# Score operands of a chain of cross-attention layers: stacked hi and lo heads against plain hi and lo tiles

**Profile.** How to read it: one execution, slowest core, us unless ns; L and a number is a source line. 1 busy time by engine, 2 the same in 40 slices (tenths; PEclk the granted TensorE clock), 3 DMA queues, 4 the chain that set the end, 5 groups by cost and what they waited for, 6 DMA issues and landing times.

```text
span 243.5 us, 4368 instructions; the slowest of 8 cores (239.5 to 243.5 us)
## 1 busy us (share of the span) xinstructions
PE 224.6 (92%) x1494; PEld 199.2 (82%) x1494; DVE 178.7 (73%) x496; ACT 153.5 (63%) x396; POOL 73.3 (30%) x50
## 2 busy tenths in 40 slices
PE   5499899979999899999799999999799789999994
PEld 4358799869999899899699998788689688998892
DVE  1556798977698657878978765688978457988972
ACT  2345599555676448969468557379647458855750
POOL 1023425721564030139817350027351500000000
PEclk9999999979999999999999999999958999999999
DMA  5899889943112554003723302000000000000000
GB/s 106 237 307 296 250 236 322 301 154 86 57 32 86 156 211 153 4 0 89 178 80 81 94 1 86 3 0 4 0 0 0 4 0 0 3 0 0 4 0 20
DMA packets 10597, 22.17 MB, mean 91 GB/s; under 512 B 880, under 2 KB 6880, under 8 KB 10192
## 3 DMA queue, kind: packets, MB, share of 16 engines
q1 hardware_dynamic: 10576, 21.90, 30.8%
HBM read 21.78 MB, written 0.11 MB: 90 GB/s over the span
## 4 chain that ended last, share of the span: by engine, by line
PE 67%; DVE 16%; ACT 6%; issue 4%; DMA 3%; SPq 1%; POOL 1%; DVEq 0%; ACTq 0%
PE bank L355 40%; PE bank L480 8%; PE bank L522 4%; PE bank L401 4%; PE bank L365 3%; DVE probs L746 3%; DMA wk_raw<-in_wk 3%; PE bank L463 3%; DVE pT_lo L673 3%; PE bank L465 3%; DVE kT L673 3%; PE bank L497 1%; DVE probs L736 1%; ACT wk_hi L544 1%; ACT pT_hi L544 1%
## 5 line engine op out<-in xcount | busy, mean ns | idle before, releaser
L355 PE MATMUL bank<-wv_hi,ctxT_hi 128*125 128x256 f32 (+1 forms) x144 | 44.8, 311 | 1.2 <-DVE kT L673 1.1
L355 PE MATMUL bank<-wv_lo,ctxT_hi 128*125 128x256 f32 (+1 forms) x144 | 41.8, 291 | 0.0
L355 PE MATMUL bank<-wv_hi,ctxT_lo 128*125 128x256 f32 (+1 forms) x144 | 41.8, 290 | 0.0
L595 ACT ACTIVATE probs<-probs,neg_max 112x375 f32<-112x375 f32 x64 | 38.3, 604 | 4.1 <-DVE neg_max L736 3.9
L673 DVE TENSOR_TENSOR kT<-bank,kT 64x376 fp32r<-64x376 f32 x48 | 26.3, 547 | 19.5 <-ACT kT L544 19.0
L853 POOL TENSOR_TENSOR wv_lo<-wv_raw,wv_hi 128x1024 fp32r<-128x1024 f32 (+2 forms) x12 | 28.8, 2399 | 36.6 <-ACT wv_hi L544 36.6
L853 POOL TENSOR_TENSOR wk_lo<-wk_raw,wk_hi 128x1024 fp32r<-128x1024 f32 (+1 forms) x12 | 28.4, 2367 | 30.1 <-ACT wk_hi L544 30.1
L544 ACT ACTIVATE kT<-bank 64x376 fp32r<-64x376 f32 x48 | 22.9, 477 | 22.6 <-PE bank L355 19.0
L544 ACT ACTIVATE pT_hi<-bank 125x336 fp32r<-125x336 f32 x64 | 25.5, 447 | 13.5 <-PE bank L480 13.4
L355 PE MATMUL bank<-ctxT_hi,wk_hi 128*128 128x376 f32 x92 | 32.7, 355 | 0.0
L673 DVE TENSOR_TENSOR pT_lo<-bank,pT_hi 125x336 fp32r<-125x336 f32 x64 | 29.5, 502 | 3.5 <-ACT pT_hi L544 3.3
(11 more groups left out here) (94 smaller groups left out, 466.8 us busy)
## 6 DMA issues: line engine op xcount, KB each, us to landing
wv_raw<-in_wv SPq DMA_DIRECT2D x11, 512.0 KB, 5.2
wk_raw<-in_wk SPq DMA_DIRECT2D x11, 512.0 KB, 5.8
wo<-in_wo SPq DMA_DIRECT2D x3, 1024.0 KB, 14.4
x_wq<-in_wq SPq DMA_DIRECT2D x2, 1024.0 KB, 10.5
wk_raw<-in_wk SPq DMA_DIRECT2D x3, 256.0 KB, 8.0
x_wq<-in_wq SPq DMA_DIRECT2D x1, 768.0 KB, 12.0
ctx_raw<-in_ctxT SPq DMA_DIRECT2D x2, 376.0 KB, 6.8
wv_raw<-in_wv_wide SPq DMA_DIRECT2D x1, 640.0 KB, 5.0
```

The costliest lines, as they stand in the source:

```text
L355: last = nc.tensor.matmul(dst, lhs(a, c), rhs(b, c), start=(i == 0), stop=(i == total - 1))
L595: nc.scalar.activation(probs[:, n % HELD, e, :], probs[:, n % HELD, e, :], ACT.Exp, bias=neg_max[:, n % HELD, e:e + 1], scale=-1.0, accum_ ...
```

**Old kernel.**

- time, median of 3 runs: 244.69 us (244.55 to 245.34)
- profiled execution, slowest core: span 243.5 us (cores 239.5 to 243.5); the page gives no other time for it
- TensorE (PE) matmuls busy: 224.6 us, 92%
- TensorE weight loads (PEld) busy: 199.2 us, 82%
- VectorE (DVE) busy: 178.7 us, 73%
- ScalarE (ACT) busy: 153.5 us, 63%
- GpSimd (POOL) busy: 73.3 us, 30%
- chain that ended last, by engine: PE 67%, DVE 16%, ACT 6%, issue 4%, DMA 3%
- keys: 48 copies on ScalarE (L544); 48 subtractions on VectorE (L673): 22.9 us; 26.3 us
- queries: 24 copies q_hi<-bank and 24 q_hi<-q_hi on ScalarE (L544); 24 subtractions on VectorE (L676): 8.4 us and 9.2 us; 9.3 us
- TensorE busy from 0 to 26 us: 18.92 us
- granted TensorE clock of the cores: 0.963 to 0.985

**Task.**

```python
q = hidden_states @ Wq
k = encoder_hidden_states @ Wk
v = encoder_hidden_states @ Wv
q = q.reshape(B, HW, HEADS, HEAD_DIM).transpose(0, 2, 1, 3)
k = k.reshape(B, T, HEADS, HEAD_DIM).transpose(0, 2, 1, 3)
v = v.reshape(B, T, HEADS, HEAD_DIM).transpose(0, 2, 1, 3)
scale = HEAD_DIM ** (-0.5)
logits = jnp.einsum('bhqd,bhkd->bhqk', q, k) * scale
...
logits = logits + col_bias[None, None, :, :]
probs = jax.nn.softmax(logits, axis=-1)
out = jnp.einsum('bhqk,bhkd->bhqd', probs, v)
out = out.transpose(0, 2, 1, 3).reshape(B, HW, HEADS * HEAD_DIM)
out = out @ Wo + bo
out = out + residual
```

**Modification.** The two heads of a pair stand in the two halves of the partitions of one hi tile and one lo tile, for keys and for queries alike. ScalarE copies a piece of keys or of queries once, over 128 partitions, and VectorE subtracts once. A pair's scores are three passes (hi*hi, hi*lo, lo*hi), each of two 64-row matmuls, one for each head, in different halves of the array. The extra semaphores of the heads go. Beside that, the tile of the value weights becomes one tile for each of its two buffers, and the result rows of layers 2 and 3 share tiles with layers 0 and 1.

```diff
-        kT = sb("kT", [P, RING, 2, 2, TP], F32R)
+        kT = split("kT", [P, RING, 2, TP])
...
-        q_hi = sb("q_hi", [P, QUARTERS, 2, 2, S], F32R)
-        q_lo = sb("q_lo", [P, QUARTERS, 2, S], F32R)
+        qT = split("qT", [P, QUARTERS, 2, S])
...
-        x_after = [sb(f"x_after{i}", [S, C]) for i in range(4)]
+        x_after = [sb(f"x_after{i}", [S, C]) for i in range(2)] * 2
...
-        wv_raw = sb("wv_raw", [P, 2, CTC, VW])
+        wv_raw = [sb(f"wv_raw{i}", [P, CTC, w]) for i, w in enumerate((QW, VW))]
...
# scores, TensorE
-                    pe.wait_ge(sems["act_q"], 2 * u + 2)
-
-                    for e in range(2):
-                        nc.tensor.matmul(ps_s[e][0:S, 0:TP], q_hi[:, u % QUARTERS, p, e, :], kT[:, u % RING, p, e, :], start=True, stop=False)
-                    for e in range(2):
-                        last = nc.tensor.matmul(ps_s[e][0:S, 0:TP], q_lo[half(e), u % QUARTERS, p, :], kT[half(e), u % RING, p, e, :],
-                                                start=False, stop=True)
+                    for a, b in PASSES:
+                        for e in range(2):
+                            last = nc.tensor.matmul(ps_s[e][0:S, 0:TP], qT[a][half(e), u % QUARTERS, p, :], kT[b][half(e), u % RING, p, :],
+                                                    start=(a == b), stop=(a == LO))
...
# a piece, ScalarE
-                    for e in range(2):
-                        copy(kT[half(e), u % RING, p, e, :], src[half(e), 0:TP]).then_inc(sems["act_head"], 1)
-                    return
+                    last = copy(kT[HI][:, u % RING, p, :], src[:, 0:TP])
...
-                    for e in range(2):
-                        copy(q_hi[half(e), which[1], :, e], chunks(src[half(e)], 2, S), -SCALE).then_inc(sems["act_head"], 1)
-
-                    for e in range(2):
-                        act.wait_ge(sems["act_head"], HEADS_SPLIT[m] - 1 + e)
-                        copy(q_hi[half(1 - e), which[1], :, e], q_hi[half(e), which[1], :, e].bitcast(F32)).then_inc(sems["act_q"], 1)
-                    return
+                    last = copy(qT[HI][:, which[1]], chunks(src, 2, S), -SCALE)
...
# a piece, VectorE
-                    for e in range(2):
-                        dve.wait_ge(sems["act_head"], HEADS_SPLIT[m] - 1 + e)
-                        last = low(kT[half(1 - e), u % RING, p, e, :], src[half(e), 0:TP], kT[half(e), u % RING, p, e, :])
+                    last = low(kT[LO][:, u % RING, p, :], src[:, 0:TP], kT[HI][:, u % RING, p, :])
...
-                    for e in range(2):
-                        dve.wait_ge(sems["act_head"], HEADS_SPLIT[m] - 1 + e)
-                        last = low_scaled(q_lo[half(e), which[1]], chunks(src[half(e)], 2, S), -SCALE, q_hi[half(e), which[1], :, e])
+                    last = low_scaled(qT[LO][:, which[1]], chunks(src, 2, S), -SCALE, qT[HI][:, which[1]])
```

More of the change, by code:

```diff
@@ L160 @@
 RINGED = [m for m, piece in enumerate(PIECES) if piece not in SCORES_BANK]
-HEADS_SPLIT = np.cumsum([2 * (piece[0] in ("keys", "queries")) for piece in PIECES]).tolist()
-SPLITS = np.cumsum([piece[0] in ("values", "keys2", "queries2") for piece in PIECES]).tolist()
+SPLITS = np.cumsum([piece[0] != "turn" for piece in PIECES]).tolist()
 AT = {step: i for i, step in enumerate(ORDER)}
@@ L195, in program @@
         wk_raw = sb("wk_raw", [P, 2, CTC, QW])
-        wv_raw = sb("wv_raw", [P, 2, CTC, VW])
+        wv_raw = [sb(f"wv_raw{i}", [P, CTC, w]) for i, w in enumerate((QW, VW))]
         wk = split("wk", [P, 2, CTC, QW])
-        wv = split("wv", [P, 2, CTC, VW])
+        wv = [[sb(f"wv_{part}{i}", [P, CTC, w], F32R) for i, w in enumerate((QW, VW))] for part in ("hi", "lo")]
         x_wq = sb("x_wq", [P, 2, CC, S + INNER])
@@ L243, in program @@
         v2 = sb("v2", [TK, TCH, KV_HEADS, GROUP_ROWS], F32R)
-        qT2 = [q_hi[:, 0].rearrange("p i e s -> p (i e) s"), q_lo[:, 0:2].rearrange("p q i s -> p (q i) s")]
+        qT2 = [part[:, 0:2].rearrange("p q i s -> p (q i) s") for part in qT]
         bank = [ctx.enter_context(nc.psum_tensor(f"bank{i}", [P, 512], F32)) for i in range(8)]
@@ L252, in program @@
             pe_p pe_s pe_t pe_pv pe_wo
-            act_ctx act_wk act_wv act_wk2 act_p act_head act_q act_exp act_t act_o act_root
+            act_ctx act_wk act_wv act_wk2 act_p act_exp act_t act_o act_root
             dve_ctx dve_p dve_wv dve_max dve_inv dve_norm dve_t dve_o dve_acc dve_step dve_table dve_ms dve_xn
@@ L304, in unit_weights @@
                 if u == V2_UNIT:
-                    sp.dma_start(wv_raw[:, u % 2], io["wv_wide"]).then_inc(sems[f"dma_wv{u % 2}"], 16)
+                    sp.dma_start(wv_raw[u % 2][:], io["wv_wide"]).then_inc(sems[f"dma_wv{u % 2}"], 16)
                 else:
-                    sp.dma_start(wv_raw[:, u % 2, :, 0:QW], io["wv"][u]).then_inc(sems[f"dma_wv{u % 2}"], 16)
+                    sp.dma_start(wv_raw[u % 2][:, :, 0:QW], io["wv"][u]).then_inc(sems[f"dma_wv{u % 2}"], 16)
             def layer_weights(i):
@@ L326, in _ @@
                 sp.dma_start(wk_raw[:, 0, part], io["wk"][0][:, part]).then_inc(sems[f"dma_ctx{i}"], 16)
-            sp.dma_start(wv_raw[:, 0, :, 0:QW], io["wv"][0]).then_inc(sems["dma_wv0"], 16)
+            sp.dma_start(wv_raw[0][:], io["wv"][0]).then_inc(sems["dma_wv0"], 16)
             sp.dma_start(wq[:, 0, :, first_quarter:], io["wq"][0][:, :, first_quarter:]).then_inc(sems["dma_wq0"], 16)
@@ L381, in values @@
                 return three(dst[0:TK, 0:width], lambda a, c: ctxT[a][:, c, t * TK:(t + 1) * TK],
-                             lambda a, c: wv[a][:, u % 2, c, 0:width], CTC)
+                             lambda a, c: wv[a][u % 2][:, c, 0:width], CTC)
             def warm_up(count):
@@ L557, in split_values_weights @@
                 width = values_width(u)
-                copy(wv[HI][:, u % 2, :, 0:width], wv_raw[:, u % 2, :, 0:width]).then_inc(sems["act_wv"], 1)
+                copy(wv[HI][u % 2][:, :, 0:width], wv_raw[u % 2][:, :, 0:width]).then_inc(sems["act_wv"], 1)
             def piece(m):
@@ L704, in piece @@
                     last = nc.vector.tensor_copy(xT(which[0]), chunks(src, CC, S))
-                elif kind not in ("keys", "queries"):
+                else:
                     dve.wait_ge(sems["act_p"], SPLITS[m])
@@ L794, in split_first_weights @@
                 part = slice(CTC // 2, CTC)
-                low(wv[LO][:, 0, part, 0:QW], wv_raw[:, 0, part, 0:QW], wv[HI][:, 0, part, 0:QW]).then_inc(sems["dve_wv"], 1)
+                low(wv[LO][0][:, part], wv_raw[0][:, part], wv[HI][0][:, part]).then_inc(sems["dve_wv"], 1)
             def tokens_and_masks():
@@ L868, in values_weights @@
                 width = slice(0, values_width(u))
-                low(wv[LO][:, u % 2, chunks, width], wv_raw[:, u % 2, chunks, width], wv[HI][:, u % 2, chunks, width]).then_inc(sems["pool_wv"], 1)
+                low(wv[LO][u % 2][:, chunks, width], wv_raw[u % 2][:, chunks, width], wv[HI][u % 2][:, chunks, width]).then_inc(sems["pool_wv"], 1)
             def scale_probs(n):
```

**After the run.** Run time went down by 3.3%.

The kernel takes 236.43 us after the change, against 244.62 us before: the ratio is 0.9666 (95% interval 0.963 to 0.9702), so it is 8.2 us faster. The profiled execution took 236.59 us and spans 234.5 us on its slowest core. The forecast was 241.8 us, with a range of 238.8 to 245.4: the direction was right, the size was not.

The account below looks back on a forecast made before the run. The prediction took TensorE, busy 224.6 of 243.5 us, to bound the kernel. Score form +2.4, direct waits -2.3, other VectorE results -2 and opening -1 summed to -2.9 us: 241.8 us, range 238.8 to 245.4.

Parts of the forecast that it names:

- the limit that was put on the gain: Whole kernel: lighter ScalarE and VectorE can give back only TensorE's 18.9 us of idle time, 7.1 in the first 26 us.
- The form of the scores: Score blocks on TensorE: three side-by-side half-height pairs take 0.88 us against 0.78, in 24 pairs of heads, +2.4 us.
- entering the narrow tiles: Start of each score block on TensorE: changing to half-height tiles may cost 0.1 us, by estimate.
- The queries: TensorE's direct waits for q_lo, 1.0 us, and q_hi, 0.7 us, counted within 2.8 us of waits, of which 2.3 taken.
- The keys: Key copies and subtractions halved: TensorE's 1.1 us direct wait, and 2 us of waits for VectorE's other results, shrink.
- the direct wait for the keys' subtraction: TensorE waiting directly for VectorE's key subtraction: 1.1 us, within 2.8 us of direct waits, of which 2.3 taken.
- what else hung on VectorE's queue: TensorE's waits for other VectorE results, queued with the key subtractions: 2 us expected back.
- The opening: Before the first scores, where keys and queries pass through ScalarE and VectorE: 1 us expected back.
- The rival: Score blocks: 64-row pairs keep 0.35 us each, +6.5 us, 5.3 us back, about 246 us; chance of slower 0.18.

**Why the forecast had the direction right and the size wrong.**

The main cause of the measured gain, from 244.62 to 236.43 us, is one instruction on VectorE for each pair of heads: the second subtraction of the keys (0.55 us, 24 times), which the change does away with. With it alone put back into the changed kernel, the time went from 236.43 to 242.24 us; by the ratios to the kernel before (0.9881 against 0.9666) that is 5.3 of the 8.2 us. Most of it is in layer 2, through one wait of TensorE and a fall of its clock behind that wait. The queries' extra copies and subtractions account for 1.7 us. The cause of the last 0.7 us is open.

- **Direction: right, but the limit that was put on the gain was not one.** The forecast said that TensorE bounds the kernel and that its 18.9 us of idle time is all that a lighter ScalarE and VectorE can give back. Idle time fell from 18.9 to 14.0 us of the span; the other 4.1 of the 9.0 us that the span lost came out of TensorE's busy time. In layer 2 the same 274 matmuls were busy for 38.4 us instead of 41.1, at a granted clock of 1.00 instead of 0.92.
- **The form of the scores, three passes of half-height pairs, forecast at +2.4 us: wrong, it costs nothing.** The forecast took the 0.26 us from one pair's start to the next in layer 2 for the cost of each of three pairs, added 0.1 us for entering the narrow tiles, for which it had no row, and set that against the 0.78 us of before. After, the pairs take 0.27, 0.17 and 0.27 us: 0.26 us was the cost of a pair at either end of a run of pairs, and one in the middle costs what one full-height matmul does. Entering the narrow tiles does cost about 0.1 us, but the kernel before paid it too, inside its 0.78 us. From the last matmul ahead of a block to the first behind it the two forms take 0.90 and 0.92 us. With the other engines' work put back, the changed kernel was 0.29% (0.7 us) under the kernel before; the moved tiles, tried alone, did nothing (ratio 1.0). The Trainium skill, in TensorEngine Tiling (Array Packing), section Key Properties, says that a change of the tiling mode drains TensorE while tiles of one mode work in parallel; the 0.27 and 0.17 us agree.
- **The queries: right.** TensorE's waits for q_lo (1.0 us) and q_hi (0.7 us) were to go, and fell to 0.2 us and nothing. With the queries' work put back 1.7 us came back, 1.3 us of it in these two waits (0.8 and 0.7 us).
- **The keys, at most 3.9 of the forecast's 5.3 us of savings (1.4 us are the queries'): wrong, too small.** The forecast counted the direct wait for the keys' subtraction (1.1 us), put what else hung on VectorE's queue at 2 us by guess, and said nothing of the clock; keys and queries together were to bring 1 us more in the opening. Measured were 5.3 to 5.5 us. The direct wait brought nothing, as 0.4 us of it stayed and a wait of 0.8 us for the values came up behind it. The waits for other results of VectorE were worth more: 1.7 us ahead of transposes in layer 2, 0.5 us for that layer's queries and 1.0 us ahead of output matmuls are gone from the trace. In layer 2 two things multiplied the keys' work.
  - *The order against GpSimd.* Two key subtractions, 1.11 us, put VectorE's next multiplication behind the start of a 2.39 us subtraction on GpSimd, and it took 2.26 us; with one subtraction of 0.55 us it began 0.30 us ahead of that start and took 0.55 us. With only the second subtraction put back it took 2.36 us. So it is on all eight cores: in every kernel that subtracts the keys twice one multiplication in layer 2 takes 2.25 to 2.36 us, and in those that subtract them once none takes over 0.85 us. The Trainium skill, in SBUF — State Buffer, section Who interferes with whom, says that of GpSimd and a VectorE instruction in a two-port mode, which tensor_scalar can enter, the one that starts first blocks the other for its whole length; the end of the long multiplication 0.21 us after GpSimd's agrees. That this is what lengthens it is read from the traces; no run moved GpSimd's work.
  - *The clock.* The delay made TensorE wait 1.73 us ahead of one group of transposes. Behind that wait the granted clock fell to 0.50 (1.2 of 2.4 GHz) for some 6.8 us, on all eight cores. Six matmuls without use put into that wait, in the kernel before, kept the clock at 1.00 there and brought 2.1 us, with no work removed: layer 2 took 42.5 us instead of 44.8. So about 2 us of the gain is clock; the other 2.4 us of what layer 2 gained are near the two waits that are gone there, 1.7 and 0.5 us.
- **The opening, 1 us: not shown.** The slowest core's opening was 1.1 us shorter, 0.8 us of it the wait for q_lo counted above; but from core to core the opening of one kernel differs by more than 2 us.
- **The rival, about 246 us, by half-height pairs at 0.35 us: did not happen.** The 0.35 us was that of a single pair with full-height matmuls on both sides, not the cost of a pair in a row of them.

The sum goes back together so: 1.7 us of queries, 5.3 to 5.5 us of keys and the 0.7 us whose cause is open are 7.7 to 7.9 of 8.2 us. Of the 9.0 us that the profiled span lost, 4.7 us are in layer 2, where the diff leaves the score matmuls and the queries as they were and only the keys filled in there changed. With the keys' copies and subtractions put back, all of these 4.7 us came back (44.8 us against 40.1 on the slowest cores), and 1.2 us in layers 0, 1 and 3 together.

**What to carry to other kernels.**

An engine that is 73% busy can still hold the one that is 92% busy: take the worth of an instruction from the wait it stands in front of, not from its length, and look at what runs beside it on the other engines, because a shift of half a microsecond can change which of two instructions goes first. A wait of TensorE that is followed by a lower granted clock costs more than its length, here about 2 us more than its 1.7; filling it with matmuls without use shows in one run how much. The changed kernel still has such a wait, 1.8 us in layer 0, as long as before the change: behind it the clock falls on seven of the eight cores, and on the eighth layer 0 takes 59.0 us, against 60.6 to 60.9 on the others. When the form of matmuls changes, cost the block as a whole, from the last matmul before it to the first one after it, and count the changes of form on both sides of the comparison.

**What the runs showed of the hardware that was not expected.**

- Half-height matmuls side by side, 376 columns wide: a pair takes 0.17 us in the middle of a run of pairs, as much as one full-height matmul, 0.27 us as the first or last of a run, and 0.35 us alone between full-height matmuls.
- VectorE's multiplication of 112x375 numbers from SBUF to SBUF took 0.41 us alone and up to 2.6 us while GpSimd subtracted. In the slowest core's trace the kernel before has five that took over 0.9 us, each of which ended 0.20 to 0.23 us after the end of a GpSimd subtraction; the kernel after has four, and the one that went is that in layer 2.
- A copy and a subtraction over 128 partitions took no longer than over 64: 482 against 477 ns on ScalarE, 547 against 547 ns on VectorE.
- 11.4 us less work on ScalarE, the keys' second copies, changed nothing that could be measured.
- One wait of TensorE did not always have the same effect. Before the change, 1.8 us in layer 0 was followed by a fall of the granted clock on four cores and by none on the other four (granted clock of the layer 0.97 and 1.00, layer 0 about 61.5 and 59.9 us). With the keys' work put back, 1.6 us in layer 2 was followed by 6.8 us at 0.50 on three cores and 3.4 us on five.
